# Three Sign activations on ScalarE take over six of VectorE's nine passes that quantize the last layer's weights

## The chip, the cores and the metric

The kernel runs on all eight cores of one Trainium2 chip. Each core takes one of the two sequences and every fourth token of it (256 tokens), and writes its own rows of the output; the cores don't wait for one another. The metric is the device time, in microseconds, of the slowest core.

## The reference

Two blocks, each with a residual. The first runs a gated recurrent cell over the 1024 steps of `x` and then a layer of 14 experts of which every token weighs its best two. The second multiplies by a modulated 256x256 matrix and runs a feed-forward layer whose weights and activations are quantized. What matters here is how a weight matrix of that last layer is quantized:

```python
def _weight_quant(w):
    scale = 1.0 / jnp.clip(jnp.mean(jnp.abs(w)), 1e-05)
    wq = jnp.clip(jnp.round(w * scale), -1.0, 1.0) / scale
    return w + jax.lax.stop_gradient(wq - w)
```

There are three such matrices (`w_gate`, `w_up`, `w_down`), each of 256 x 1024. After the scaling every weight is rounded to an integer and clipped to -1, 0 or 1.

## The kernel before

The recurrence is solved by repeated passes over the whole sequence and fills the first half of the time. Then come the logits, the choice of experts, and a loop over the 14 experts, all of which are computed for all 256 tokens of the core. The last layer follows.

The kernel is written engine by engine: each engine runs its own list of instructions strictly in order, and semaphores alone tie the lists together (`wait_ge` holds up everything behind it on that engine). There is no planner; the order written in the loops is the order of execution.

One expert `e` passes through the engines like this. ScalarE copies the two halves of the expert's weights, w1 and w2, to 16 bits (`high`, L715), and VectorE computes what is left over (`low`, L1088); both are used as weights. TensorE multiplies the tokens with w1 (`up`, L473), ScalarE applies Gelu in four pieces of 256 (L725) and copies the result to 16 bits in two pieces (L728) (`hidden`), VectorE computes what that copy left over (`hidden_low`, L1084), TensorE multiplies with w2 (`down`, L486), and VectorE adds the result to the sum over experts (`accumulate`, L1158, two instructions).

The loops are staggered. ScalarE's turn `e` does `hidden(e)`, then `high(e, 1)` for w2 of this expert, then `high(e + 2, 0)` for w1 of the one after next. VectorE's turn `e` does `hidden_low(e + 1)`, `low(e + 1, 1)`, `low(e + 3, 0)`, `accumulate(e)`. TensorE's turn `e` does `down(e)` and then the two halves of `up(e + 2)`. `hidden(e + 1)` waits until `hidden_low(e)` is through, as both experts share one 32-bit buffer; `down(e)` waits for `hidden_low(e)` and `low(e, 1)`; `up(e + 2)` waits for `low(e + 2, 0)`.

The three matrices of the last layer arrive in `l1_raw` while the experts run. At the end of its turns 5, 6 and 7 VectorE sums their magnitudes (L1125), TensorE adds these over the partitions after `down(8)` (L463), and VectorE makes the scales at the end of its turn 8 (L1130, L1132). Then come the nine passes (`ternary`), each over 128 x 2048 elements, three for a matrix: multiply by the scale and add `ROUND` = 1.5 * 2^23, which leaves the rounded integer in the low bits of the 32-bit number (L1143); subtract `ROUND` and take the minimum with 1 (L1145); take the maximum with -1 and write 16 bits (L1147). Two passes stand at the end of each of the turns 8 to 11 and the ninth at the end of turn 12. The last layer's products wait for all three matrices (`wq_made`).

Of the kernel before, what the change touches and what calls it, by code (L numbers as in the profile page):

```python
# [5 lines left out]
P = 128  # L6
# [40 lines left out]
ROUND = 1.5 * 2.0 ** 23  # L47

F32, F16, BF16, I32 = mybir.dt.float32, mybir.dt.float16, mybir.dt.bfloat16, mybir.dt.int32
ALU, ACT = mybir.AluOpType, mybir.ActivationFunctionType  # L50
# [7 lines left out]
def build(nc, a):  # L58
    ctx = ExitStack()
    with ctx:  # L60
        def sb(name, shape, dt=F32):
            return ctx.enter_context(nc.sbuf_tensor(name, shape, dt))
# [47 lines left out]
        desc_i = sb("desc_i", [P, NE], I32)  # L110
        mhalf = sb("mhalf", [P, NT])
        round_up = sb("round_up", [P, 1])
        ident_h = sb("ident_h", [P, P])

        vb = sb("vb", [P, 3 * KD])
# [43 lines left out]
        l1_raw = pre[:].rearrange("p i g b c -> p (i g b c)").bitcast(F32).rearrange("p (i c) -> p i c", i=3)  # L159
        l1_q = cut(parts, 0, 3 * INNER * KD // 2).bitcast(BF16).rearrange("p (i c) -> p i c", i=3)  # L160
# [4 lines left out]
        wabs, wsum, wscale = (cut(room, 8330 + 4 * i, 3) for i in range(3))  # L165
# [95 lines left out]
        @block.gpsimd  # L261
        def _(pool):
            g = nc.gpsimd
            g.memset(ident[:], 0.0).then_inc(s["pool_chain"], 1)
            g.memset(ident_bf[:], 0.0).then_inc(s["pool_chain"], 1)
            g.iota(desc_i[:], pattern=[[-1, NE]], base=NE, channel_multiplier=0).then_inc(s["pool_chain"], 1)
            pool.wait_ge(s["pool_chain"], 3)
            for m in (ident, ident_bf):
                g.affine_select(out=m[:], in_=m[:], compare_op=ALU.not_equal, fill=1.0,
                                base=0, pattern=[[-1, P]], channel_multiplier=1).then_inc(s["const_made"], 1)  # L270
            g.tensor_copy(desc[:], desc_i[:]).then_inc(s["const_made"], 1)
            g.memset(ones[:], 1.0).then_inc(s["const_made"], 1)
            pool.wait_ge(s["const_made"], 2)
            g.tensor_scalar(ident_in[:], ident[:], INJECT, None, ALU.mult).then_inc(s["const_made"], 1)
            g.tensor_scalar(ident_half[:], ident[:], INJECT / 2, None, ALU.mult).then_inc(s["const_made"], 1)
            g.memset(mhalf[:], -0.5).then_inc(s["pool_chain"], 1)
            g.memset(round_up[:], ROUND).then_inc(s["pool_chain"], 1)
            g.tensor_scalar(ident_h[:], ident[:], 1.0 / H_SCALE, None, ALU.mult).then_inc(s["const_made"], 1)

            pool.wait_ge(s["ld_small"], 16 * 7)  # L280
            pool.wait_ge(s["ld_c"], 16)
            pool.wait_ge(s["loop_done"], 1)
            for k in range(KD):
                g.tensor_scalar(mix_y[:, k], mixw[:, k], cond_col[:, k:k + 1], D ** -0.5, ALU.mult, ALU.mult).then_inc(s["mix_chain"], 1)
            g.tensor_tensor(mix_sq, mix_rows[:], cond_bc[:].unsqueeze(1).broadcast_to([P, NT, D]), ALU.mult).then_inc(s["msq_made"], 1)
            pool.wait_ge(s["msum_made"], NT)
            g.tensor_scalar(msum[:], msum[:], 1e-8, None, ALU.add).then_inc(s["mix_chain"], 1)
            pool.wait_ge(s["mix_chain"], KD + 1)
            pool.wait_ge(s["pool_chain"], 5)
            g.tensor_tensor(dnorm[:], msum[:], mhalf[:], ALU.pow).then_inc(s["dnorm_made"], 1)  # L290

        @block.tensor
# [274 lines left out]
        def _(act):  # L567
            A = nc.scalar.activation
# [12 lines left out]
            for n in range(NBL):  # L581
# [18 lines left out]
                for m in range(KD):  # L600
                    last = A(pre[:, 0, R_, n, m * BL:(m + 1) * BL], sum_m(R_, n, m), ACT.Identity,
                             bias=vb_in[:, R_ * KD + m:R_ * KD + m + 1], scale=1.0 / INJECT)
# [106 lines left out]
            def high(e, which):  # L709
                act.wait_ge(ld_e[e], 16)  # L710
                if which:
                    act.wait_ge(s["dn_made"], NT * (e - 1))
                else:
                    act.wait_ge(s["up_made"], 2 * (e - 1))
                A(w_part(e, which, 0), w_raw(e, which), ACT.Copy, scale=W_SCALE).then_inc(s["hi_made"], 1)  # L715

            def hidden(e):
                for half in range(2):
                    act.wait_ge(s["up_made"], 2 * e + half + 1)
                    if e:  # L720
                        act.wait_ge(s["hid_made"], e)
                    if e > 1:
                        act.wait_ge(s["dn_made"], NT * (e - 1))
                    for f in (2 * half, 2 * half + 1):
                        A(hid[:, f], p_up[e % 2][half][:, f % 2 * TOK:(f % 2 + 1) * TOK], ACT.Gelu, bias=b1_sb[:, e, f:f + 1],  # L725
                          scale=1.0 / PRE_SCALE).then_inc(s["gelu_made"], 1)
                    act.wait_ge(s["gelu_made"], KF * e + 2 * half + 2)
                    A(hid_hi[:, e % 2, 2 * half:2 * half + 2], hid[:, 2 * half:2 * half + 2], ACT.Copy).then_inc(s["hid32_made"], 1)  # L728
# [14 lines left out]
            for e in range(2, NE):  # L743
                hidden(e)
                if e == 2:
                    act.wait_ge(s["gateT_made"], 1)
                    A(gateT, p_small[0:NE, P:P + TOK], ACT.Copy).then_inc(s["gateT_copied"], 1)
                high(e, 1)
                if e + 2 < NE:
                    high(e + 2, 0)  # L750

            act.wait_ge(s["x_chain"], NT + 4)
            act.wait_ge(s["pool_chain"], 5)
            A(xr[:, 1], p_mix[1][:, 0:D], ACT.Identity, bias=round_up[:], scale=x_scale[:, 1:2]).then_inc(s["xr_made"], 1)
            for t in range(NT):
                act.wait_ge(s["qT_made"], t + 1)
# [16 lines left out]
        def _(dve):  # L773
            V = nc.vector
# [305 lines left out]
            def hidden_low(e):  # L1080
                dve.wait_ge(s["hid32_made"], 2 * e + 2)
                if e > 1:
                    dve.wait_ge(s["dn_made"], NT * (e - 1))
                V.tensor_tensor(hid_lo[:, e % 2], hid, hid_hi[:, e % 2], ALU.subtract).then_inc(s["hid_made"], 1)  # L1084

            def low(e, which):
                dve.wait_ge(s["hi_made"], done_at[e, which])
                V.scalar_tensor_tensor(out=w_part(e, which, 1), in0=w_raw(e, which), scalar=W_SCALE, in1=w_part(e, which, 0),  # L1088
                                       op0=ALU.mult, op1=ALU.subtract).then_inc(s["lo_made"], 1)
# [33 lines left out]
            def magnitudes(i):  # L1123

                V.tensor_reduce(wabs[:, i:i + 1], l1_raw[:, i], X, ALU.add, apply_absolute_value=True).then_inc(s["wabs_made"], 1)  # L1125
# [5 lines left out]
                dve.wait_ge(s["wsc_made"], 1)  # L1131
                V.reciprocal(wscale[:], wsum[:]).then_inc(s["wsc_made"], 1)  # L1132

            def ternary(n):

                i, stage_ = n // 3, n % 3
                w = l1_raw[:, i]
                if n == 0:
                    dve.wait_ge(s["wsc_made"], 2)
                if stage_:  # L1140
                    dve.wait_ge(s["wq_chain"], 2 * i + stage_)
                if stage_ == 0:
                    V.tensor_scalar(w, w, wscale[:, i:i + 1], ROUND, ALU.mult, ALU.add).then_inc(s["wq_chain"], 1)  # L1143
                elif stage_ == 1:
                    V.tensor_scalar(w, w, ROUND, 1.0, ALU.subtract, ALU.min).then_inc(s["wq_chain"], 1)  # L1145
                else:
                    V.tensor_scalar(l1_q[:, i], w, -1.0, None, ALU.max).then_inc(s["wq_made"], 1)  # L1147


            hidden_low(1)  # L1150
            low(3, 0)
# [14 lines left out]
            for e in range(1, NE):  # L1166
                if e + 1 < NE:
                    hidden_low(e + 1)
                    low(e + 1, 1)
                if e + 3 < NE:  # L1170
                    low(e + 3, 0)
                if e == 1:
                    dve.wait_ge(s["base_made"], 1)
                    V.tensor_copy(acc.rearrange("p n d -> p (n d)"), p_base[:, 0:NT * D]).then_inc(s["base_taken"], 1)
                    dve.wait_ge(s["base_taken"], 1)
                    accumulate(0)
                accumulate(e)
                if e in (5, 6, 7):
                    if e == 5:
                        dve.wait_ge(s["ld_l1"], 16 * 3)  # L1180
                    magnitudes(e - 5)
                if e == 8:
                    weight_scales()
                if 8 <= e <= 12:
                    for n in range(2 * (e - 8), min(2 * (e - 7), 9)):
                        ternary(n)

            for t in range(NT):
                dve.wait_ge(s["mix_made"], t + 1)
# [119 lines left out]
```

## Time and profile before

| | |
|---|---|
| median of 3 runs | 245.91 us (245.48 to 246.25) |
| the profiled execution's own time | 246.99 us |
| its span on the slowest core (core 6) | 245.5 us |
| spans of the eight cores | 241.5 to 245.5 us |
| busy: TensorE matmul, VectorE, ScalarE, GpSimd | 185.5, 198.3, 164.1, 7.5 us |
| experts' loop, first `up` to last `accumulate`, about | 131 to 222 us |

The span is the time from the first to the last instruction on the slowest core. Times in the rows are microseconds from the start of the span. An engine's busy share is an average over stages with different limits: VectorE's 198 us don't say that it bounds every stage, and a stage has to be looked at by itself. In a timeline a row stands for one instruction or for several of one form behind one another (`x2`); the brackets at its end give the idle time of the engine ahead of it and what ended it. The start of a row minus the end of the row above it, on the same engine, can be slightly negative, since an instruction starts while its predecessor drains.

### The profile page before, as it was taken

Reading aid. Unit: us, or ns where it says so; the run is one execution under the profiler, and the core shown is the slowest. Engines: PE = TensorE matmul, PEld = TensorE weight load, DVE = VectorE, ACT = ScalarE, POOL = GpSimd, SP = SyncE. Lnnn points to the kernel's source line nnn. Section 1 sums busy time; section 2 is a strip of 40 time slices with the busy share of each in tenths; the row PEclk is TensorE's granted clock in tenths of the full one; section 3 lists DMA queues with packets and bytes.
Section 4 is the critical chain, followed back from the end, with each engine's and each line's share of the span. In section 5 each row is a group of like instructions: output and inputs, shape, how many; then the busy total and the mean of one; then the engine's idle time right before and its main releaser. Section 6 shows DMA issues by size and latency. Waiting matters only on the chain.

```text
span 245.5 us, 4556 instructions; the slowest of 8 cores (241.5 to 245.5 us)
## 1 busy us (share of the span) xinstructions
PE 185.5 (76%) x1385; PEld 140.1 (57%) x1386; DVE 198.3 (81%) x362; ACT 164.1 (67%) x309; POOL 7.5 (3%) x21
## 2 busy tenths in 40 slices
PE   0256799998999877746349798999887978674744
PEld 0243466667888634423147687888776876442222
DVE  0477779999989999999945768688999999976392
ACT  2247878887888887755659887789876776601730
POOL 5000000000000000000003020000000000000000
PEclk9999999999999999999858999999999999979775
DMA  4999940000291000000006995545000000000001
GB/s 122 302 302 350 344 155 0 4 0 0 92 352 75 1 0 0 3 0 0 1 0 200 266 371 196 171 171 175 3 0 0 3 1 4 0 0 0 0 0 45
DMA packets 4515, 22.77 MB, mean 93 GB/s; under 512 B 894, under 2 KB 1292, under 8 KB 2316
## 3 DMA queue, kind: packets, MB, share of 16 engines
q1 hardware_dynamic: 4348, 22.47, 27.2%
q8 instruction: 12, 0.20, 0.4%
q14 instruction: 11, 0.09, 0.1%
q10 hardware_dynamic: 144, 0.01, 0.0%
HBM read 22.21 MB, written 0.26 MB: 92 GB/s over the span
## 4 chain that ended last, share of the span: by engine, by line
PE 41%; DVE 22%; issue 16%; ACT 14%; DMA 4%; DVEq 1%; ACTq 0%; SPq 0%; PEld 0%; PEldq 0%
PE bank L303 18%; PE bank L486 9%; PE bank L473 7%; DVE w_split_sb L1088 4%; DMA head<-in_first 4%; ACT room L725 3%; PE bank L298 3%; ACT w_split_sb L715 2%; ACT room L630 2%; DVE room L1084 2%; DVE room L938 2%; DVE room L1013 1%; DVE room L944 1%; PE bank L546 1%; DVE room L1158 1%
## 5 line engine op out<-in xcount | busy, mean ns | idle before, releaser
L486 PE MATMUL bank<-w_split_sb,room 128*128 128x256 f16 x336 | 40.5, 279 | 10.3 <-DVE w_split_sb L1088 8.3
L486 PEld LDWEIGHTS bank<-w_split_sb,room 128*128 128x128 f16 x336 | 33.0, 100 | 16.8 <-issue 12.3
L630 ACT ACTIVATE room<-bank,vb_act 128x256 f32<-128x256 f32 x72 | 30.2, 475 | 14.7 <-PE bank L303 14.5
L303 PE MATMUL bank<-parts 128*128 128x256 f16 x192 | 28.9, 308 | 14.2 <-ACT parts L580 8.5
L473 PE MATMUL bank<-hT_hi,w_split_sb 128*128 128x256 f16 x224 | 34.8, 280 | 0.3 <-ACT room L728 0.3
L725 ACT ACTIVATE room<-bank,b_sb 128x256 f32<-128x256 f32 x56 | 23.3, 466 | 15.7 <-DVE room L1084 7.9
L303 PEld LDWEIGHTS bank<-parts 128*128 128x128 f16 x192 | 20.4, 109 | 19.3 <-issue 15.4
L303 PE MATMUL bank<-room,parts 128*128 128x256 f16 x144 | 21.5, 272 | 8.0 <-DVE room L1018 8.0
L298 PE MATMUL bank<-pre,ident_in 128*128 128x512 f16 x72 | 23.8, 385 | 4.4 <-DVE room L944 4.4
L473 PEld LDWEIGHTS bank<-hT_hi,w_split_sb 128*128 128x128 f16 x224 | 22.4, 101 | 3.5 <-issue 0.5
L303 PEld LDWEIGHTS bank<-room,parts 128*128 128x128 f16 x144 | 13.4, 97 | 17.9 <-issue 11.7
L1084 DVE TENSOR_TENSOR room<-room 128x1024 f16<-128x1024 f32 x14 | 17.1, 1222 | 7.9 <-ACT room L728 7.8
L303 PE MATMUL bank<-state,parts 128*128 128x256 f16 x160 | 23.3, 277 | 0.0
L473 PE MATMUL bank<-hT_lo,w_split_sb 128*128 128x256 f16 x112 | 21.9, 278 | 0.0
L857 DVE TENSOR_TENSOR_SCAN state<-keep,taken 128x515 f16<-128x515 f16 x16 | 19.6, 1228 | 0.2
L1088 DVE SCALAR_TENSOR_TENSOR w_split_sb<-main,w_split_sb 128x1024 f16<-128x1024 f32 x16 | 19.2, 1220 | 0.4 <-ACT w_split_sb L715 0.2
L728 ACT ACTIVATE room<-room 128x512 f16<-128x512 f32 x28 | 17.7, 632 | 2.6
L303 PEld LDWEIGHTS bank<-state,parts 128*128 128x128 f16 x160 | 15.9, 99 | 5.0 <-issue 0.6
L715 ACT ACTIVATE w_split_sb<-main 128x1024 f16<-128x1024 f32 x16 | 16.3, 1042 | 0.0
L938 DVE TENSOR_TENSOR_SCAN room<-room 128x515 f32<-128x515 f32 x12 | 14.7, 1228 | 0.8
L1158 DVE SCALAR_TENSOR_TENSOR room<-bank,room 128x256 f32<-128x256 f32 x28 | 12.3, 479 | 1.8 <-PE bank L486 1.6
L473 PEld LDWEIGHTS bank<-hT_lo,w_split_sb 128*128 128x128 f16 x112 | 11.2, 100 | 1.5
(185 smaller groups left out, 281.9 us busy)
## 6 DMA issues: line engine op xcount, KB each, us to landing
main<-in_w SPq DMA_DIRECT2D x10, 1024.0 KB, 12.9
head<-in_w SPq DMA_DIRECT2D x4, 1024.0 KB, 9.0
head<-in_first SPq DMA_DIRECT2D x2, 768.0 KB, 9.9
head<-in_first SPq DMA_DIRECT2D x2, 512.0 KB, 8.9
pre<-in_wgT SPq DMA_DIRECT2D x1, 1024.0 KB, 13.1
pre<-in_wuT SPq DMA_DIRECT2D x1, 1024.0 KB, 14.5
pre<-in_wdT SPq DMA_DIRECT2D x1, 1024.0 KB, 16.3
head<-in_uw SPq DMA_DIRECT2D x1, 768.0 KB, 13.0
```

The lines of the kernel that those rows point to most:

```text
L298: mm(sums(gt, n)[:], weights[:], pre[:, part, gt, n % NBL], start=(part == pieces[0]), stop=True, skip_group_check=True)
L303: last = mm(sum_m(gt, n, m), weights[:, gt, k, m * P:(m + 1) * P], values[:, k], start=(first and k + m == 0), stop=True, skip_group_check ...
L473: last = mm(p_up[e % 2][half][:, f % 2 * TOK:(f % 2 + 1) * TOK], w1_part(e, part)[:, k, f * P:(f + 1) * P], states[:, k], start=(i + k == ...
L486: last = mm(p_dn(e, t), values[:, e % 2, f, t * P:(t + 1) * P], w2_part(e, part)[:, f], start=(i + f == 0), stop=(i == 2 and f == KF - 1), ...
L630: last = A(values[:, n % of, m], sum_m(gt, n, m), ACT.Tanh, bias=vb_act[:, gt * KD + m:gt * KD + m + 1], scale=0.5 / SUM_SCALE)
L715: A(w_part(e, which, 0), w_raw(e, which), ACT.Copy, scale=W_SCALE).then_inc(s["hi_made"], 1)
L725: A(hid[:, f], p_up[e % 2][half][:, f % 2 * TOK:(f % 2 + 1) * TOK], ACT.Gelu, bias=b1_sb[:, e, f:f + 1], scale=1.0 / PRE_SCALE).then_inc(s ...
L728: A(hid_hi[:, e % 2, 2 * half:2 * half + 2], hid[:, 2 * half:2 * half + 2], ACT.Copy).then_inc(s["hid32_made"], 1)
L857: V.tensor_tensor_scan(flat(state16[:, n % NBL])[:, 0:SPAN], flat(keep16[:, n % 3])[:, 0:SPAN], flat(taken16[:, n % 2])[:, 0:SPAN], 0.0, A ...
L938: V.tensor_tensor_scan(flat(state32[:, n % NBL])[:, 0:SPAN], flat(keep[:, n % 3])[:, 0:SPAN], flat(taken[:, n % 2])[:, 0:SPAN], 0.0, ALU.m ...
L1084: V.tensor_tensor(hid_lo[:, e % 2], hid, hid_hi[:, e % 2], ALU.subtract).then_inc(s["hid_made"], 1)
L1088: V.scalar_tensor_tensor(out=w_part(e, which, 1), in0=w_raw(e, which), scalar=W_SCALE, in1=w_part(e, which, 0), op0=ALU.mult, op1=ALU.subt ...
```

## The change

VectorE keeps the first pass of each matrix alone, the scaling and rounding, one at the end of each of its turns 8, 9 and 10. The other two passes are replaced by one activation on ScalarE: Sign of the rounded number with a bias of `-ROUND`, which is -1, 0 or 1 and is written as 16 bits to `l1_q`. The three Sign activations stand at the end of ScalarE's turns 9, 10 and 11, behind the two `high`, each behind a wait for its rounding. GpSimd fills one more column of constants, `round_down`, and two waits count it.

```diff
@@ gpsimd
             g.memset(round_up[:], ROUND).then_inc(s["pool_chain"], 1)
+            g.memset(round_down[:], -ROUND).then_inc(s["pool_chain"], 1)
@@ scalar, loop over experts
                 high(e, 1)
                 if e + 2 < NE:
                     high(e + 2, 0)
+                if 9 <= e <= 11:
+
+                    act.wait_ge(s["wq_chain"], e - 8)
+                    act.wait_ge(s["pool_chain"], 6)
+                    A(l1_q[:, e - 9], l1_raw[:, e - 9], ACT.Sign, bias=round_down[:]).then_inc(s["wq_made"], 1)
@@ vector
-            def ternary(n):
-
-                i, stage_ = n // 3, n % 3
+            def rounded(i):
+
                 w = l1_raw[:, i]
-                if n == 0:
+                if i == 0:
                     dve.wait_ge(s["wsc_made"], 2)
-                if stage_:
-                    dve.wait_ge(s["wq_chain"], 2 * i + stage_)
-                if stage_ == 0:
-                    V.tensor_scalar(w, w, wscale[:, i:i + 1], ROUND, ALU.mult, ALU.add).then_inc(s["wq_chain"], 1)
-                elif stage_ == 1:
-                    V.tensor_scalar(w, w, ROUND, 1.0, ALU.subtract, ALU.min).then_inc(s["wq_chain"], 1)
-                else:
-                    V.tensor_scalar(l1_q[:, i], w, -1.0, None, ALU.max).then_inc(s["wq_made"], 1)
-
+                V.tensor_scalar(w, w, wscale[:, i:i + 1], ROUND, ALU.mult, ALU.add).then_inc(s["wq_chain"], 1)
@@ vector, loop over experts
-                if 8 <= e <= 12:
-                    for n in range(2 * (e - 8), min(2 * (e - 7), 9)):
-                        ternary(n)
+                if 8 <= e <= 10:
+                    rounded(e - 8)
```

## Rows read from the trace of the kernel before

**Rows 1.** The page's chain that ended last: shares of the span by engine.
```profile
PE 41%; DVE 22%; issue 16%; ACT 14%; DMA 4%; DVEq 1%; ACTq 0%; SPq 0%; PEld 0%; PEldq 0%
```
**Rows 2.** Waits from 184 to 222 us: engine, line, releaser; total, times, longest.
```profile
PE bank L486 <- DVE w_split_sb L1088: 7.6, 5, 2.8
```
**Rows 3.** Timeline of VectorE, 184 to 222 us: start, length, line, form, count.
```profile
188.85 2.36 DVE L1088 SCALAR_TENSOR_TENSOR w_split_sb<-main,w_split_sb 128x1024 f16<-128x1024 f32 x2
191.12 0.87 DVE L1158 SCALAR_TENSOR_TENSOR room<-bank,room 128x256 f32<-128x256 f32 x2
...
192.45 1.29 DVE L1143 TENSOR_SCALAR pre<-pre,room 128x2048 f32<-128x2048 f32 x1
...
194.99 1.22 DVE L1084 TENSOR_TENSOR room<-room 128x1024 f16<-128x1024 f32 x1
...
198.39 0.87 DVE L1158 SCALAR_TENSOR_TENSOR room<-bank,room 128x256 f32<-128x256 f32 x2
199.18 1.22 DVE L1147 TENSOR_SCALAR parts<-pre 128x2048 bf16<-128x2048 f32 x1
...
201.50 1.22 DVE L1084 TENSOR_TENSOR room<-room 128x1024 f16<-128x1024 f32 x1
...
213.75 1.22 DVE L1084 TENSOR_TENSOR room<-room 128x1024 f16<-128x1024 f32 x1
214.89 1.22 DVE L1088 SCALAR_TENSOR_TENSOR w_split_sb<-head,w_split_sb 128x1024 f16<-128x1024 f32 x1
```
**Rows 4.** Timeline of ScalarE, 184 to 222 us.
```profile
185.62 1.99 ACT L715 ACTIVATE w_split_sb<-main 128x1024 f16<-128x1024 f32 x2
189.97 0.84 ACT L725 ACTIVATE room<-bank,b_sb 128x256 f32<-128x256 f32 x2 [2.36 <-PE bank L473]
190.90 0.63 ACT L728 ACTIVATE room<-room 128x512 f16<-128x512 f32 x1
...
192.35 0.63 ACT L728 ACTIVATE room<-room 128x512 f16<-128x512 f32 x1
192.89 1.99 ACT L715 ACTIVATE w_split_sb<-main 128x1024 f16<-128x1024 f32 x2
196.35 0.84 ACT L725 ACTIVATE room<-bank,b_sb 128x256 f32<-128x256 f32 x2 [1.48 <-PE bank L473]
```
**Rows 5.** Timeline of TensorE's matmuls, 176 to 222 us.
```profile
195.93 0.38 PE L473 MATMUL bank<-hT_lo,w_split_sb 128*128 128x256 f16 x2
197.70 2.78 PE L486 MATMUL bank<-w_split_sb,room 128*128 128x256 f16 x24 [1.39 <-DVE w_split_sb L1088]
...
210.88 2.78 PE L486 MATMUL bank<-w_split_sb,room 128*128 128x256 f16 x24 [1.26 <-DVE w_split_sb L1088]
216.47 4.38 PE L486 MATMUL bank<-w_split_sb,room 128*128 128x256 f16 x24 [2.81 <-DVE w_split_sb L1088]
```
**Rows 6.** ScalarE's groups by form, 125 to 246 us: busy, mean ns of one.
```profile
L715 ACT ACTIVATE w_split_sb<-main 128x1024 f16<-128x1024 f32 x16 | 16.3, 1042 | 0.0
...
L765 ACT ACTIVATE main<-main,round_up,room 128x1024 f32<-128x1024 f32 x1 | 1.2, 1242 | 1.4 <-DVE room L1226 1.4
L742 ACT ACTIVATE room<-room 128x256 f32<-128x256 f32 x2 | 0.8, 401 | 0.0
```
**Rows 7.** Timeline of ScalarE, 124 to 141 us: a table load and what follows.
```profile
128.39 1.28 ACT L731 ACT_TABLE_LOAD   x1
129.68 0.20 ACT L731 ACTIVATE warm<-warm 128x1 f32<-128x1 f32 x1
```
**Rows 8.** Stretches of core 6: length, busy PE, PEld, DVE, ACT, POOL, granted clock, DMA.
```profile
216.40:218.00 1.60, 1.53 (x8) 1.11 (x9) 1.60 (x3) 0.00 (x0) 0.00 (x0) 0.50 0.00 0
...
219.00:220.00 1.00, 1.00 (x7) 0.74 (x6) 0.54 (x2) 0.00 (x0) 0.00 (x0) 0.61 0.00 0
220.00:221.00 1.00, 0.93 (x9) 0.62 (x8) 0.67 (x2) 0.00 (x0) 0.00 (x0) 1.00 0.00 0
```
**Rows 9.** Timeline of GpSimd, 0 to 8 us.
```profile
3.88 0.10 POOL L277 MEMSET round_up<- 128x1 f32 x1
```

More of the change, by code:

```diff
@@ L112, in build @@
         round_up = sb("round_up", [P, 1])
+        round_down = sb("round_down", [P, 1])
         ident_h = sb("ident_h", [P, P])
@@ L288, in _ @@
             pool.wait_ge(s["mix_chain"], KD + 1)
-            pool.wait_ge(s["pool_chain"], 5)
+            pool.wait_ge(s["pool_chain"], 6)
             g.tensor_tensor(dnorm[:], msum[:], mhalf[:], ALU.pow).then_inc(s["dnorm_made"], 1)
@@ L750, in _ @@
                     high(e + 2, 0)
+                if 9 <= e <= 11:
+                    act.wait_ge(s["wq_chain"], e - 8)
+                    act.wait_ge(s["pool_chain"], 6)
+                    A(l1_q[:, e - 9], l1_raw[:, e - 9], ACT.Sign, bias=round_down[:]).then_inc(s["wq_made"], 1)
             act.wait_ge(s["x_chain"], NT + 4)
-            act.wait_ge(s["pool_chain"], 5)
+            act.wait_ge(s["pool_chain"], 6)
             A(xr[:, 1], p_mix[1][:, 0:D], ACT.Identity, bias=round_up[:], scale=x_scale[:, 1:2]).then_inc(s["xr_made"], 1)
```

## The prediction

> **What bounds the kernel now.** I read the cores' spans first: the eight lie between 241.5 and 245.5 us, and no core waits for another, so the slowest core's trace speaks for all. Next the chain of waits: TensorE holds 41% of the path, VectorE 22%, ScalarE 14% [rows 1]; it says only that the path alternates. So I went to the stretch that the change touches, 184 to 222 us, the last experts. The summary of waits there shows TensorE's `down` (L486) waiting five times, 7.6 us in all, for VectorE's `low` (L1088) [rows 2]. The timelines of the three engines give the reason. In an expert's turn VectorE does `hidden_low` (L1084), two `low`, two `accumulate` and two of the nine weight passes back to back, 6.51 us from the L1084 at 194.99 to the next at 201.50 [rows 3]; TensorE has a gap of 1.39 us before its `down` at 197.70 and one of 1.26 us before that at 210.88 [rows 5], so it does not set the pace. ScalarE has slack: before its Gelu at 189.97 it sat idle 2.36 us, before that at 196.35 1.48 us [rows 4]. So VectorE bounds these turns, and the weight passes, two per turn, are what makes it the slowest engine.
>
> **How the two engines' turns stand to each other.** I number ScalarE's and VectorE's turns as the loops do. VectorE's turn e-1 begins with `hidden_low(e)`, which needs ScalarE's `hidden(e)`. So ScalarE's turn e runs beside VectorE's turn e-1, and ScalarE is free some microseconds earlier: in turn 9 its last `high` ends at 185.62 + 1.99 = 187.61 [rows 4], and VectorE's turn 8 ends with the weight passes from 192.45 on [rows 3]. ScalarE uses that lead to run `hidden(10)` from 189.97 on, while VectorE still finishes turn 8.
>
> **What the change takes away.** Six of nine passes on VectorE. One pass is 1.22 us long (the row at 199.18, [rows 3]), so up to 6 x 1.22 = 7.3 us of VectorE's time goes, and five of the six lie ahead of the last `low` at 214.89. That would be the gain, if nothing else were waited for.
>
> **What it adds: a wait in front of ScalarE's next turn.** `Sign` number i stands at the end of ScalarE's turn 9+i and waits for rounding i, which is the last thing in VectorE's turn 8+i. By the paragraph on the turns that is the same stretch of time, so ScalarE gives up its whole lead. Queued behind the waiting instruction on ScalarE are `hidden(10)`, `hidden(11)`, `hidden(12)`, with the `high` passes behind them; VectorE's next turn begins with `hidden_low` of just these, and `low` needs the `high`. Three times the engines take turns where they used to overlap.
>
> **Sign's own time.** The trace has no Sign and no ScalarE pass over 2048 elements. The nearest rows: a copy of 512 takes 0.63 us [rows 4], one of 1024 takes 1.042 us, an Identity of 1024 with two per-partition operands takes 1.242 us [rows 6]. From the first two, 0.80 ns per element, so 1.04 + 0.82 = 1.86 us for a copy of 2048; Sign has one per-partition operand (the bias), so half of the 0.20 us more: 1.96 us, near 1.86 because the slope is well known. I take 1.95. Bounds: 1.86 below, twice 1.242 = 2.48 above. Whether Sign needs a table load is not shown; the bounds are none and two per Sign (to Sign and back to Gelu), a load being 1.28 us, with the next instruction at 129.68 right behind it [rows 7]. Square (L742) and Copy (L715) run amid Gelu, and their lines have no load among ScalarE's groups [rows 6], and Sign is of their simple kind: I take none, and keep six loads as a rival.
>
> The Trainium skill (ScalarE: Activation LUTs, "Table sets: the hidden batching unit") says that cheap functions ride in every table set as filler and that only a change of set costs a load, and the trace agrees for Copy and Square. If Sign is such a filler the sum below stands; if it is not, the same page ("What ACT_TABLE_LOAD costs") gives about 2.66 us a switch with its drain, six of them 16 us, against the 1.29 us from the load's start to the next instruction in rows 7.
>
> **The sum.** Let A(e) be the start of the first Gelu of `hidden(e)`. From turn 10 [rows 4]: the second copy of `hidden` ends at 192.35 + 0.63, A + 3.01; the two `high` start at A + 2.92 and end by A + 4.91. VectorE: a signal from VectorE to ScalarE takes 0.14 us (194.99 + 1.22 to 196.35, [rows 3, 4]), and I put the other way at 0.15 too. Then `hidden_low` at A + 3.16, `low` 1.14 later (213.75 to 214.89), `accumulate` after two `low`, 2.27 later (188.85 to 191.12), the rounding 0.79 later (198.39 to 199.18), done 1.29 later [rows 3]: A + 8.65. Sign starts at A + 8.80 and lasts 1.95; the next Gelu starts 0.09 before its end, as an activation does behind another (192.89 against 192.98, [rows 4]). One round is 3.16 + 1.14 + 2.27 + 0.79 + 1.29 + 0.15 + 1.86 = 10.66 us, against 6.38 before (189.97 to 196.35, [rows 4]).
>
> Everything up to the first rounding is unchanged: it ends at 192.45 + 1.29 = 193.74. Sign 0 starts at 193.89, so A(10) = 195.75 (before: 189.97); A(11) = 206.41; A(12) = 217.07. From here there is no rounding in VectorE's turns. `hidden_low(12)` starts at 220.23 and ends at 221.45; `hidden(13)` needs its shared buffer free, so A(13) = 221.60. `hidden_low(13)` at 224.76, `low(13,1)` at 225.90, done at 227.12, and `down(13)` follows 0.36 later (214.89 + 1.22 to 216.47, [rows 3, 5]) at 227.48. Before it was at 216.47: 11.0 us later.
>
> **TensorE's clock gives something back.** `down(13)` before took 4.38 us where the `down` at 210.88 took 2.78: it came after 2.81 us of waiting, and the granted clock was 0.50 (the lower level, 1.2 GHz) from 216.4 to 218, 0.61 from 219 to 220 and 1.00 (2.4 GHz) after 220; gaps of 1.39 and 1.26 us left no such mark [rows 5, 8]. After the change `down(10)`, `down(11)` and `down(12)` each follow an idle stretch: `low(10,1)` ends at 201.28, so `down(10)` starts at 201.64 where `up(11)` ended at 195.93 + 0.38 = 196.31 [rows 5]; 4.38 us for it and some 2.6 for `up(12)` leave TensorE idle from 208.6 to 212.3, and again from 219.3 to `down(12)` at 222.95. They run slowly, which costs nothing: `accumulate` and `hidden` need them later than they end. But `down(12)` then ends at 227.33, and `down(13)` follows it with hardly a gap at the full clock: 2.78 in place of 4.38 us, 1.6 us back. So the end of `down(13)` moves from 220.85 to 230.26, 9.4 us later. Behind it stands the last layer, the same as before; its weights are ready (Sign 2 ends at 217.2), and its first transposes come well after that, so no step there changes.
>
> **The small edits.** The memset of `round_down` is one more like that of `round_up`, 0.10 us at 3.9 us [rows 9], ahead of `ident_h`, which is read first in the expert stage; without that cover it would cost its 0.1 us. The waits on `pool_chain` for 6 in place of 5 were met long before. ScalarE's and SyncE's other queues are not passed by anything, and no load is issued in this stretch.
>
> The profiled execution took 246.99 us (span 245.5 and 1.5 around it), 1.1 above the median of 245.91. The sum against its own time gives 256.4; against the median 245.9 + 9.4 = **255.3 us**.
>
> **Rivals.**
> *Sign has its table apart.* Each Sign then loads after its wait, and the next `hidden` loads Gelu again, both on the round: 6 x 1.29 = 7.7 us, 263.0. For it: a load stands where ScalarE takes up Exp [rows 7]. Against it: Copy, Identity and Square change no table.
> *The clock gives nothing back.* If TensorE's gaps end otherwise, `down(13)` waits again behind an idle stretch and takes 4.38: 11.0 us in place of 9.4, 256.9; and a Sign at its upper bound adds 3 x 0.53. This is the same mechanism, and its upper edge is 258.5; its lower edge is Sign at 1.86, waits a little shorter and a better clock in the last layer, 254.
> *The rounding is made before ScalarE asks for it (faster).* Then Sign waits for nothing, hides in ScalarE's slack of 1.5 to 2.4 us [rows 4], and VectorE's five passes ahead of the last `low` go: 5 x 1.22 = 6.1 us, within the 7.6 us that TensorE waits for `low` [rows 2]: 239.8. It decides at one point: whether rounding 0 ends before 187.61. It ends at 193.74, and it can't be earlier, since the scales need the sums that TensorE makes after `down(8)`.
> *Only the first wait costs.* If later turns regained the lead, A(10)'s 5.8 us would remain, 251.7. Against it: each Sign waits for the end of the VectorE turn that began with the `hidden` just ahead of it.
>
> **How the numbers follow.** The forecast with its clock variant has 0.78, its own range 254 to 258.5; the table loads 0.14; only the first wait 0.03; faster 0.03; something unseen 0.02. The range runs from 253.5 to 264.5, to take in the loads. About 0.3% is what a measurement of this kernel can tell from none: faster 0.03, same 0.01, slower 0.96.
>
> **What would show it.** ScalarE idle about 6 us ahead of the first Sign and about 3.9 us (A + 4.91 to A + 8.80) ahead of the others, released by the rounding; L1084 idle about 5 us before each of three turns, released by L728; Sign near 1.95 us; no load between Gelus; `down(13)` 2.8 us long and 11 us later. Wrong would be a Sign that starts with no wait, or a turn of VectorE under 8 us.

## The result, and the profile after

The changed kernel takes 257.94 us (257.77 to 258.13, 4 runs) against 245.97 us before: 1.0489 times as long, with an interval of 1.047 to 1.0508. The forecast was 255.3 us in a range of 253.5 to 264.5. The slowest core's span grew from 245.5 to 255.8 us, and the profiled execution took 257.88 us. In some executions the cores of one die show a lower granted clock and the time is some per cent longer; the medians and ratios here leave those out.

The page of the kernel after first: busy time and count per engine, and the shares of the chain that ended last. (The page is that of a core with a span of 255.3 us; the timelines below are of the slowest, core 6 as before.)

```profile
PE 190.5 (75%) x1386; PEld 142.4 (56%) x1386; DVE 191.4 (75%) x356; ACT 169.5 (66%) x312; POOL 7.5 (3%) x22
...
PE 36%; DVE 23%; issue 18%; ACT 16%; DMA 5%; DVEq 1%; ACTq 1%; SPq 0%; PEld 0%; PEldq 0%
```

VectorE is busy 6.9 us less than before and ScalarE 5.4 us more; the two together do less, and the time rose by 12 us. ScalarE has 312 instructions where it had 309: three Signs and no further table load. The shares of the chain have moved by 5 points at most [rows 1]; the summary of waits from 184 to 234 us says what has (engine, line, releaser; total, times, longest).

```profile
DVE room L1091 <- ACT room L730: 17.4, 4, 5.5
...
PE bank L488 <- DVE w_split_sb L1095: 14.7, 5, 5.4
ACT parts L757 <- DVE pre L1146: 14.1, 3, 6.3
```

The third line is new: Sign (L757) waits 14.1 us for the rounding (L1146). The first shows the answer to it: `hidden_low` (L1091), which VectorE began without a wait at 194.99 and 201.50 [rows 3], now waits 17.4 us for ScalarE's `hidden` (L730). TensorE's wait for `low` has grown from 7.6 us [rows 2] to 14.7. The two engines stand in each other's way in turn, as their timelines show. ScalarE after (start, length, line, form; in brackets the idle time ahead and what ended it), to be read against [rows 4]:

```profile
194.31 2.00 ACT L757 ACTIVATE parts<-pre,round_down 128x2048 bf16<-128x2048 f32 x1 [6.28 <-DVE pre L1146]
196.22 0.82 ACT L727 ACTIVATE room<-bank,b_sb 128x256 f32<-128x256 f32 x2
...
205.01 2.00 ACT L757 ACTIVATE parts<-pre,round_down 128x2048 bf16<-128x2048 f32 x1 [3.90 <-DVE pre L1146]
206.92 0.82 ACT L727 ACTIVATE room<-bank,b_sb 128x256 f32<-128x256 f32 x2
...
215.71 2.00 ACT L757 ACTIVATE parts<-pre,round_down 128x2048 bf16<-128x2048 f32 x1 [3.90 <-DVE pre L1146]
217.61 0.82 ACT L727 ACTIVATE room<-bank,b_sb 128x256 f32<-128x256 f32 x2
218.82 0.63 ACT L730 ACTIVATE room<-room 128x512 f16<-128x512 f32 x1 [0.39 <-ACT room L727]
```

And VectorE after, the rows that answer to [rows 3]:

```profile
192.88 1.28 DVE L1146 TENSOR_SCALAR pre<-pre,room 128x2048 f32<-128x2048 f32 x1
199.38 1.22 DVE L1091 TENSOR_TENSOR room<-room 128x1024 f16<-128x1024 f32 x1 [5.22 <-ACT room L730]
...
210.08 1.23 DVE L1091 TENSOR_TENSOR room<-room 128x1024 f16<-128x1024 f32 x1 [5.22 <-ACT room L730]
...
221.07 1.22 DVE L1091 TENSOR_TENSOR room<-room 128x1024 f16<-128x1024 f32 x1 [5.51 <-ACT room L730]
```

Read them as one chain: the rounding ends at 194.16, Sign starts at 194.31 and lasts 2.00, Gelu follows at 196.22, `hidden_low` at 199.38, and the next turn's Gelu comes 10.70 us after that one (206.92), the third 10.69 us later again (217.61). Before, these turns took 6.4 to 6.7 us. While ScalarE waits, nothing behind Sign can start, although `up(10)` had ended at 191.5. The matmuls after, of `down(10)` to `down(13)`:

```profile
202.11 4.23 PE L488 MATMUL bank<-w_split_sb,room 128*128 128x256 f16 x24 [5.37 <-DVE w_split_sb L1095]
...
212.80 5.28 PE L488 MATMUL bank<-w_split_sb,room 128*128 128x256 f16 x24 [3.85 <-DVE w_split_sb L1095]
...
223.79 2.78 PE L488 MATMUL bank<-w_split_sb,room 128*128 128x256 f16 x24 [2.70 <-DVE w_split_sb L1095]
228.35 2.78 PE L488 MATMUL bank<-w_split_sb,room 128*128 128x256 f16 x24 [1.78 <-DVE w_split_sb L1095]
```

`down(13)` starts 11.9 us later than at 216.47 [rows 5], and ends at 231.13 instead of 220.85, 10.3 us later, as it now takes 2.78 us instead of 4.38. What lies behind it is unchanged: 24.65 us to the end of the span before, 24.67 after.

### The profile page after: what moved, and what is told of

It is laid out like the page before. It is cut to its first block, busy times and chain, and to the rows that moved or that the text cites. A ratio compares the mean times of both kernels' runs of the same rounds, so it can differ in the third digit from the quotient of the medians.

```text
span 255.3 us, 4555 instructions; the slowest of 8 cores (252.5 to 255.8 us)
## 1 busy us (share of the span) xinstructions
PE 190.5 (75%) x1386; PEld 142.4 (56%) x1386; DVE 191.4 (75%) x356; ACT 169.5 (66%) x312; POOL 7.5 (3%) x22
## 4 chain that ended last, share of the span: by engine, by line
PE 36%; DVE 23%; issue 18%; ACT 16%; DMA 5%; DVEq 1%; ACTq 1%; SPq 0%; PEld 0%; PEldq 0%
PE bank L305 16%; PE bank L488 8%; PE bank L475 5%; DMA head<-in_first 5%; DVE w_split_sb L1095 4%; ACT room L727 4%; PE bank L300 3%; ACT room L632 2%; DVE room L1091 2%; DVE room L1156 2%; ACT w_split_sb L717 2%; ACT room L730 2%; DVE room L945 2%; DVE pre L1146 1%; DVE room L1020 1%
## 5 line engine op out<-in xcount | busy, mean ns | idle before, releaser
L488 PE MATMUL bank<-w_split_sb,room 128*128 128x256 f16 x336 | 44.1, 295 | 16.3 <-DVE w_split_sb L1095 15.2
L488 PEld LDWEIGHTS bank<-w_split_sb,room 128*128 128x128 f16 x336 | 34.9, 105 | 24.6 <-issue 18.0
L632 ACT ACTIVATE room<-bank,vb_act 128x256 f32<-128x256 f32 x72 | 30.1, 475 | 14.7 <-PE bank L305 14.5
L1091 DVE TENSOR_TENSOR room<-room 128x1024 f16<-128x1024 f32 x14 | 17.1, 1222 | 25.5 <-ACT room L730 25.3
L475 PE MATMUL bank<-hT_hi,w_split_sb 128*128 128x256 f16 x224 | 35.6, 284 | 0.2 <-ACT room L730 0.2
L730 ACT ACTIVATE room<-room 128x512 f16<-128x512 f32 x28 | 17.7, 630 | 2.9 <-ACT room L727 0.4
L757 ACT ACTIVATE parts<-pre,round_down 128x2048 bf16<-128x2048 f32 x3 | 6.0, 2002 | 14.1 <-DVE pre L1146 14.1
L945 DVE TENSOR_TENSOR_SCAN room<-room 128x515 f32<-128x515 f32 x12 | 14.7, 1226 | 0.8
```

Source lines behind the costliest of these rows:

```text
L475: last = mm(p_up[e % 2][half][:, f % 2 * TOK:(f % 2 + 1) * TOK], w1_part(e, part)[:, k, f * P:(f + 1) * P], states[:, k], start=(i + k == ...
L488: last = mm(p_dn(e, t), values[:, e % 2, f, t * P:(t + 1) * P], w2_part(e, part)[:, f], start=(i + f == 0), stop=(i == 2 and f == KF - 1), ...
L632: last = A(values[:, n % of, m], sum_m(gt, n, m), ACT.Tanh, bias=vb_act[:, gt * KD + m:gt * KD + m + 1], scale=0.5 / SUM_SCALE)
L945: V.tensor_tensor_scan(flat(state32[:, n % NBL])[:, 0:SPAN], flat(keep[:, n % 3])[:, 0:SPAN], flat(taken[:, n % 2])[:, 0:SPAN], 0.0, ALU.m ...
```

## The experiments

Theory 1: the harm is the wait, since Sign asks for a rounding that VectorE makes only at the end of the same stretch. Theory 2: the harm is Sign's 6 us on ScalarE, wherever in the turns they stand. The first four kernels ran on one chip, beside the kernel before, which took 246.7 us there.

**Sign one turn later.**

```diff
-                if 9 <= e <= 11:
+                if 10 <= e <= 12:
 
-                    act.wait_ge(s["wq_chain"], e - 8)
+                    act.wait_ge(s["wq_chain"], e - 9)
                     act.wait_ge(s["pool_chain"], 6)
-                    A(l1_q[:, e - 9], l1_raw[:, e - 9], ACT.Sign, ...
+                    A(l1_q[:, e - 10], l1_raw[:, e - 10], ACT.Sign, ...
```

> The three Signs stand one turn of ScalarE later (turns 10 to 12), each with its wait for the rounding. Theory 1 (the wait does the harm, as it asks for a rounding that VectorE makes at the end of the same stretch): the rounding is now done a turn before it is asked for, so Sign starts with no wait, ScalarE needs about 6.8 us in turns 10 and 11 (2.92 + 1.99 + 1.9) and 5.9 in turn 12, the turns are about as long as before, and VectorE no longer holds up hidden_low(13): 244 to 246 us. Rival, theory 2 (the harm is the 6 us of Sign put on ScalarE in a stretch where it has 1.5 to 2.4 us of slack per turn): the place in the turns hardly matters, 250 us or more.

Measured: 245.52 us, 0.9958 of the kernel before (0.9927 to 0.9989). ScalarE's timeline of this kernel:

```profile
195.15 1.99 ACT L757 ACTIVATE parts<-pre,round_down 128x2048 bf16<-128x2048 f32 x1
197.04 0.81 ACT L727 ACTIVATE room<-bank,b_sb 128x256 f32<-128x256 f32 x2
...
201.83 1.99 ACT L757 ACTIVATE parts<-pre,round_down 128x2048 bf16<-128x2048 f32 x1
203.72 0.81 ACT L727 ACTIVATE room<-bank,b_sb 128x256 f32<-128x256 f32 x2
```

No brackets: Sign waits for nothing. The Gelus are 6.68 us apart, and ScalarE now sets the pace, with hardly any slack. The same Signs, one turn on, and 12 us of loss turn into a gain of 1. Theory 2, for which the place hardly matters, falls.

**Sign behind the loop.** The block is taken out of the turns and stands ahead of ScalarE's first instruction of the last layer:

```diff
+            act.wait_ge(s["pool_chain"], 6)
+            for i in range(3):
+                act.wait_ge(s["wq_chain"], i + 1)
+                A(l1_q[:, i], l1_raw[:, i], ACT.Sign, bias=round_down[:]).then_inc(s["wq_made"], 1)
```

> The three Signs stand behind ScalarE's last expert turn, where it idled 9.3 us in the changed kernel (11.9 before); VectorE keeps the three roundings in its turns 8 to 10. Theory 1: no wait and no Sign in the turns, VectorE's turns 9 and 10 come to 5.5 us, TensorE's own 5.3 us per turn sets the pace, down(13) starts 4 to 5 us earlier than in the kernel before and may keep the full clock: 239 to 242 us. Theory 2 expects the same here up to the gain of the passes taken from VectorE: 240 to 245. A third possibility, that the Signs in the gap are not hidden and the last layer waits for wq_made: 245 to 248.

Measured: 242.04 us, 0.9813 (0.9755 to 0.987). ScalarE and then TensorE in this kernel's timelines:

```profile
209.33 5.77 ACT L757 ACTIVATE parts<-pre,round_down 128x2048 bf16<-128x2048 f32 x3
220.41 0.56 ACT L761 ACTIVATE main<-bank,round_up,room 128x256 f32<-128x256 f32 x1 [5.32 <-DVE room L1196]
...
211.37 4.45 PE L488 MATMUL bank<-w_split_sb,room 128*128 128x256 f16 x24 [2.04 <-DVE w_split_sb L1095]
```

Sign's three passes fit into ScalarE's gap with 5.32 us to spare, and VectorE's six passes are gone for good. The median lies at the upper edge of what was expected; the rows give a reason. `down(13)` starts 19.5 us after the first rounding (191.86 in this trace), where the kernel before took 24.0 (192.45 to 216.47), so 4.5 us are gained; but soon after its start the granted clock fell (1.00 during the wait of 2.04 us, 0.70 from 211.37 to 213, 0.50 from there to 215), and it takes 4.45 us, so on this core, the slowest, the 1.6 us of clock are not. On five of the eight cores `down(13)` takes 2.78 us after the same wait.

**The wait alone.** As the last kernel, with the wait left in the turns and no Sign behind it:

```diff
+                if 9 <= e <= 11:
+                    act.wait_ge(s["wq_chain"], e - 8)
```

> The three waits for the rounding stay in ScalarE's turns 9 to 11, where the changed kernel has them, but the Signs behind them are moved after the last turn. Theory 1: the turns still alternate, a round is 10.66 - 1.86 = 8.80 us, so the starts of hidden(10), (11), (12) are at about 193.9, 202.7 and 211.5, and down(13) starts some 5.4 us later than in the kernel before: 249 to 251.5 us. Theory 2: waits without work cost nothing, and the time is that of e2, 240 to 245.

Measured: 251.46 us, 1.0174 (1.0114 to 1.0234). ScalarE's first Gelus of turns 10, 11 and 12:

```profile
193.89 0.84 ACT L727 ACTIVATE room<-bank,b_sb 128x256 f32<-128x256 f32 x2 [6.39 <-DVE pre L1148]
...
202.81 0.84 ACT L727 ACTIVATE room<-bank,b_sb 128x256 f32<-128x256 f32 x2 [4.01 <-DVE pre L1148]
...
211.72 0.84 ACT L727 ACTIVATE room<-bank,b_sb 128x256 f32<-128x256 f32 x2 [4.01 <-PE bank L488]
```

Three instructions that do no work cost 9.4 us against the kernel with the Signs behind the loop. The starts are those expected, 193.9, 202.7 and 211.5, within some 0.2 us. The bracket of the last names TensorE, but its idle time is that of the second, and the wait is the same.

**Sign alone.** Sign stays in turns 9 to 11 and reads a buffer that is in place:

```diff
-                    act.wait_ge(s["wq_chain"], e - 8)
+                    act.wait_ge(ld_e[NE - 1], 16)
                     act.wait_ge(s["pool_chain"], 6)
-                    A(l1_q[:, e - 9], l1_raw[:, e - 9], ACT.Sign, ...
+                    A(l1_q[:, e - 9], raw(NE - 1), ACT.Sign, ...
```

> The three Signs stay in ScalarE's turns 9 to 11 but read a weight buffer of expert 13 that is in place long before, so they wait for no rounding (the last layer's weights are then not the quantized ones: that part of the computation is left out). Theory 1: Sign in turn 9 lies in ScalarE's slack, turns 10 and 11 take 6.8 us in place of 6.4 to 6.5, VectorE is relieved of six passes: 241.5 to 245 us. Theory 2: the same load on ScalarE as in the changed kernel, 250 us or more.

Measured: 243.10 us, 0.9843 (0.9789 to 0.9897). The first Sign and what follows it on ScalarE, then the third and what follows, then `down(13)`:

```profile
187.75 1.99 ACT L757 ACTIVATE parts<-head,round_down 128x2048 bf16<-128x2048 f32 x1
190.21 0.84 ACT L727 ACTIVATE room<-bank,b_sb 128x256 f32<-128x256 f32 x2 [0.47 <-PE bank L475]
...
201.71 1.99 ACT L757 ACTIVATE parts<-head,round_down 128x2048 bf16<-128x2048 f32 x1
203.60 0.81 ACT L727 ACTIVATE room<-bank,b_sb 128x256 f32<-128x256 f32 x2
204.80 0.63 ACT L730 ACTIVATE room<-room 128x512 f16<-128x512 f32 x1 [0.39 <-ACT room L727]
...
214.33 2.78 PE L488 MATMUL bank<-w_split_sb,room 128*128 128x256 f16 x24 [1.77 <-DVE w_split_sb L1095]
```

In turn 9 Sign lies wholly in ScalarE's slack; 0.47 us of the 2.36 [rows 4] are left.

These kernels make a square. The table gives, for the eight cores of each profiled execution, the time from the start of the first rounding to the end of `down(13)`, which leaves out how the first half of an execution went. The least of the eight is in each kernel that of a core whose `down(13)` took 2.78 us, so the least times compare at the same clock.

| | least, us | most, us | least against before |
|---|---|---|---|
| before | 26.79 | 28.40 | |
| neither in the turns (Sign behind the loop) | 22.28 | 23.97 | -4.51 |
| Sign alone | 24.41 | 24.46 | -2.38 |
| wait alone | 32.61 | 33.61 | +5.82 |
| both: the change | 38.24 | 38.96 | +11.45 |

Without the wait Sign costs 2.1 us, about a third of what its three passes take; the wait alone costs 10.3 us; both cost 16.0. With the wait in place Sign costs 5.6 us, nearly all of its length three times: a round is 8.9 us without it and 10.7 with it. Most of the loss is the wait's, and the wait puts Sign on the path.

**A faster version.** In the kernel with Sign behind the loop `down(13)` came last. For expert 13 the copy of w2 is put ahead of `hidden(13)` on ScalarE, and its remainder ahead of `hidden_low(13)` on VectorE:

```diff
+                if e == NE - 1:
+                    high(e, 1)
                 hidden(e)
...
+                    if e + 1 == NE - 1:
+                        low(e + 1, 1)
+                        hidden_low(e + 1)
```

> The kernel with the Signs behind the loop, and for the last expert the copy and remainder of w2 (high and low of (13, 1)) ahead of hidden(13) and hidden_low(13), where ScalarE idled 1.43 us and VectorE 1.67 us. down(13) then follows hidden_low(13), which ended at 209.87, by 0.36 us: it starts some 1.1 us earlier. If its wait is then short enough for the full clock it also takes 2.78 in place of 4.45 us: 239 to 240.5 us, with the clock as before some 241 us. If the last turn was not on the path to the end: 242.

Measured: 0.9736 of the kernel before (0.9711 to 0.9761), that is 244.65 us against 251.28 us. The last two kernels ran on another chip, where the kernel before took some 2% longer and the first rounding began 4 to 5 us later in their traces (medians of the eight cores), so only ratios are compared: 6.6 us gained, where the version above gained 4.6. The intervals of the two ratios just touch; the traces tell the two apart: from the first rounding to the end of `down(13)` the eight cores took 21.04 to 21.86 us, where the version above took 22.28 to 23.97. The end of `down(13)` in the timelines of VectorE and TensorE:

```profile
212.45 1.22 DVE L1098 SCALAR_TENSOR_TENSOR w_split_sb<-head,w_split_sb 128x1024 f16<-128x1024 f32 x1
214.21 1.23 DVE L1094 TENSOR_TENSOR room<-room 128x1024 f16<-128x1024 f32 x1 [0.54 <-ACT room L730]
...
215.69 2.78 PE L488 MATMUL bank<-w_split_sb,room 128*128 128x256 f16 x24 [0.79 <-DVE room L1094]
```

From the first rounding (197.43 here) to the start of `down(13)` it is 18.3 us instead of 19.5, and after a wait of 0.79 us `down(13)` takes 2.78 us instead of 4.45; so it does on seven of the eight cores (3.00 us on the other). Both parts of the expectation came; its 239 to 240.5 us are to be held against the ratio, which makes 240.2 us of the 246.7 above.

**The change once more.**

> The changed kernel itself once more, beside the kernel before. The traces of the slowest cores gave 10.3 us between the two, the medians 12.0. If the 1.7 us of difference came from one slow execution of the kernel before being the profiled one, the medians stay 11 to 12 us apart; if the medians of the earlier session were off, some 10.3 us.

Measured beside the same runs as the kernel above: 262.53 us against 251.28, 1.0455 (1.042 to 1.049), 11.3 us. That is nearer to the first difference of medians than to the 10.3 us between the two spans; with the longer executions here it does not settle the last microsecond.

## Why the prediction was right, and where a step missed

- **VectorE bounds the turns.** Shown by the two kernels without the wait: 3.9 and 4.6 us gained. The rival "the rounding is made before ScalarE asks" is just their case, and its price of 6.1 us was too high: at the same clock the stretch of the table shrinks by 4.5 us, since TensorE's turn, 5.39 us between `down`s in the kernel with Sign behind the loop, soon takes over.
- **Sign's length.** 2.00 us against 1.95 from the slope of two copies. The Trainium skill (ScalarE: Activation LUTs, "What ACT_TABLE_LOAD costs") gives 280 ns and 0.833 ns per element with a bias from a pointer, about 1.99 us for 2048; the trace agrees.
- **No table load.** Shown by the count of instructions and by the Gelu that follows Sign without a gap (196.22). That rival is out; it had the upper part of the range.
- **The round of 10.66 us.** Measured 10.70 and 10.69. The waits ahead of Sign, 6.28, 3.90 and 3.90 us, are the 6 and 3.9 of the prediction; those of `hidden_low`, 5.2 to 5.5, its 5. The kernel with the wait alone shows that it is the cause. "Only the first wait costs" is out: all three do. The 0.14 us for a signal from VectorE were read off a row whose bracket names TensorE; they stand confirmed, as Sign starts 0.15 us after the rounding ends (194.16 to 194.31).
- **The clock.** This step missed. The prediction let the slowest core's trace speak for all and took the 4.38 us of `down(13)` from it. Before, all eight cores wait 2.80 or 2.81 us ahead of `down(13)`; four of them (0, 1, 5 and 6) then take 4.02 to 4.38 us and the other four 2.78. Core 4 starts it 0.02 us before core 6 and has the granted clock of 1.00 throughout:

```profile
216.45 2.78 PE L486 MATMUL bank<-w_split_sb,room 128*128 128x256 f16 x24 [2.80 <-DVE w_split_sb L1088]
```

So only half of the cores had some 1.2 to 1.6 us to be given back. From the first rounding to the end of `down(13)` the change adds 9.9 us on core 6, 11.45 at equal clock (the table), where the sum has 11.0 without the clock, and 11.05 between the medians of the eight cores (27.42 and 38.47). Core 6 did get its 1.6 us back, but by luck, on another course. Forecast were 4.38 us for each of `down(10)` to `down(12)`, and `down(13)` close behind at 2.78. `down(11)` took 5.28 us and the `up` behind it began slowly too; the gap before `down(12)` was 2.70 us instead of 3.7, and `down(12)` and, after 1.78 us, `down(13)` ran at the full clock. The forecast course came on cores 0, 2, 3 and 5: `down(12)` at the lower clock, `down(13)` right behind, 7.72 to 8.05 us for both.

- **The total.** Forecast +9.4 us, measured +12.0. Between the spans of core 6 it is 10.3: 0.43 us lie ahead of the first rounding (192.45 before, 192.88 after; over the cores of these two executions it starts at 189.8 to 192.9, so this is no sign of the change), and some 0.45 between the first rounding and `down(13)`, 0.39 of it the pause at 218.82 that no row of before could show. The other 1.7 us are no part of the two spans. One part of them, 1.0 us: the profiled execution of the kernel before lay that much above the median of its runs (246.99 against 245.97), that of the changed kernel did not. The forecast added to the median a difference worked out on a core that had the slow `down(13)`. In the medians of the eight cores the clock gives back 0.4 us (11.45 less 11.05) and not 1.6, which would account for most of this; it is argued and not shown, as of the other executions of the kernel before no trace is kept. The other part, 0.6 us, lies around the span: the time was 1.5 us above the longest span before and 2.1 after. In all compared executions in which ScalarE does not wait in the turns it is 1.5 to 1.6 us, in those of the changed kernel and of the wait alone 1.5 to 2.4, so it comes with the wait; how stays open.

## What to carry to other kernels

A pass that moves to a less busy engine takes its input's finishing time with it: before counting what the move saves, lay the two engines' turns side by side and see whether the input is ready when the new engine comes to it. An engine that runs ahead lives on that lead, and one wait for the end of the other's turn turns overlap into alternation, at the price of the sum of both turns. Move the waiting work behind the lead, a turn later or into a gap, and the loss is gone: here +12 us became -1 and -4.6. And before a term is read off the slowest core, see whether the other cores show it too.

## What the runs showed of the hardware

- How long TensorE waited does not by itself tell whether its clock falls, even within one execution: before, after 2.80 us on every core, `down(13)` takes 2.78 us on four cores and 4.02 to 4.38 on four; with Sign behind the loop, after 2.04 us, 2.78 us on five and 4.11 to 4.45 on three. On core 6 before, the granted clock is 0.50 from 217 to 219, on core 4 it is 1.00.
- In the changed kernel and in that with Sign alone, ScalarE pauses for 0.39 us inside `hidden(12)`, right after the third Sign, at the same instruction (L730, at 218.82 and 204.80), and does so on all eight cores. The kernels with Sign in other places don't show it there. Its cause is open.
